# A last stage in seven turns, an attention sort of the edges alone, an operand of the count in PSUM, and later sort turns beside the experts

## What was changed

1. `mix_experts` now has the gathers of the nodes' sums (they stood at the end of `attend`) and works out the gates in seven turns of 14 tiles, each but the first in the middle of the mixing of the tiles before. Three experts of a tile are added by TensorE, and one by VectorE; before it was two and two.
2. Attention's sorter sorts the 131,072 edges (1,024 keys on a partition). The 12,544 keys of the loops and the filling are made in descending order in the other half of the tile, and 20 steps of a merge over 2,048 keys a partition join the two.
3. In the second graph layer the numbers 0 to 127 that the one-hot operand compares with lie in a PSUM bank. The ring of banks for the products goes from 7 to 6 there.
4. The transposes of the first sort beside the eight experts are placed by `FILL` 0.9 of TensorE's order instead of 0.8.

```diff
-E_FREE, G_FREE = 11, 11
+E_FREE, G_FREE = 11, 10
...
+def merge_steps(free):
+    yield "swap", 1 << free
+    yield "turn", free + 8
+    for j in range(6, -1, -1):
+        yield "swap", 1 << j
+    for j in range(free - 1, 6, -1):
+        yield "swap", 1 << j
+    yield "turn", free + 8
+    for j in range(6, -1, -1):
+        yield "swap", 1 << j
...
+    def width(self, i):
+        return 1 << self.free if i < self.joint else self.n
...
             @block.gpsimd
             def _(pool):
-                for v in (high, low):
-                    nc.gpsimd.iota(v[:, GCH:GREC], pattern=[[P, TILES]], base=0, channel_multiplier=1).then_inc(filled, 1)
-                    nc.gpsimd.memset(v[:, GREC:w.n], NPAD).then_inc(filled, 1)
+                nc.gpsimd.iota(own, pattern=[[-1, m]], base=m * P - 1, channel_multiplier=-m).then_inc(filled, 1)
...
-        NB = BANKS - 1 if tally else BANKS
+        NB = BANKS - 2 if tally else BANKS
...
+                if tally:
+                    nc.vector.tensor_copy(iota_ps[:, 0:P], k.iota[:, :]).then_inc(iota_done, 1)
...
-                        nc.vector.tensor_tensor(hot[:, g % 2, 0:n, :, :], bc(bc(k.iota[:, :], 2, 1), n, 1), bc(tally.fields[:, at:at + n, :], P, 3),
+                        nc.vector.tensor_tensor(hot[:, g % 2, 0:n, :, :], bc(bc(iota_ps[:, 0:P], 2, 1), n, 1), bc(tally.fields[:, at:at + n, :], P, 3),
                                                 ALU.is_equal).then_inc(hot_done, 1)
...
-FILL = 0.8
+FILL = 0.9
...
-                for t in range(TILES):
-                    pool.indirect_dma_start(out=nodes[:, t, :], out_offset=None, in_=res, in_offset=at(last_i[:, t:t + 1])).then_inc(nodes_in, 16)
-                pool.wait_ge(nodes_in, TILES * 16)
...
+    W, T, E, M = HEADS * GEXP, TILES, GEXP, 2 * GROUP
+    S, TURNS = W + HEADS, TILES // M
...
+            @block.gpsimd
+            def _(pool):
+                for t in range(T):
+                    pool.indirect_dma_start(out=nodes[:, t, :], out_offset=None, in_=res,
+                                            in_offset=bass.IndirectOffsetOnAxis(ap=last_i[:, t:t + 1], axis=0)).then_inc(nodes_in[t // M], 16)
...
                     if t >= R:
-                        pe.wait_ge(taken, t - R + 1)
+                        pe.wait_ge(mixed, t - R + 1)
                     out = sum_ps[t % R][:, 0:D]
                     nc.tensor.matmul(out, k.ident[:, :], rows[g % XB][:, j, :], start=True, stop=False)
                     pe.wait_ge(drawn, t + 1)
-                    for n in range(2):
-                        ins = nc.tensor.matmul(out, diag[t % R][:, n, :], made[g % YB][:, j, (n + 2) * D:(n + 3) * D], start=False, stop=n == 1)
+                    for n in range(1, E):
+                        ins = nc.tensor.matmul(out, diag[t % R][:, n - 1, :], made[g % YB][:, j, n * D:(n + 1) * D], start=False, stop=n == E - 1)
                     ins.then_inc(summed, 1)
...
+                gates(0)
                 for t in range(T):
                     g, j = t // GROUP, t % GROUP
-                    whole, y = rows[g % XB][:, j, :], made[g % YB]
+                    if t % M == GROUP and t // M + 1 < TURNS:
+                        gates(t // M + 1)
                     dve.wait_ge(summed, t + 1)
-                    nc.vector.scalar_tensor_tensor(whole, y[:, j, 0:D], gate[:, t, 0:1], sum_ps[t % R][:, 0:D], ALU.mult, ALU.add).then_inc(taken, 1)
-                    dve.wait_ge(taken, t + 1)
-                    nc.vector.scalar_tensor_tensor(whole, y[:, j, D:2 * D], gate[:, t, 1:2], whole, ALU.mult, ALU.add).then_inc(mixed, 1)
+                    nc.vector.scalar_tensor_tensor(rows[g % XB][:, j, :], made[g % YB][:, j, 0:D], gate[:, t, 0:1], sum_ps[t % R][:, 0:D],
+                                                   ALU.mult, ALU.add).then_inc(mixed, 1)
```

More of the change, by code:

```diff
@@ L389, in sort_steps, with __init__ @@
                 yield "swap", 1 << j
+def merge_steps(free):
[8 more added lines that the diff above has]
+        yield "swap", 1 << j
 class Sorter:
-    def __init__(self, s, free, weighted):
-        self.free, self.n, self.weighted = free, 1 << free, weighted
-        self.pieces = self.n // 512 * (2 if weighted else 1)
+    def __init__(self, s, free, weighted, joined=False):
+        self.free, self.n, self.weighted = free, (2 if joined else 1) << free, weighted
         self.key = [s.sb(f"key{h}", [P, self.n], F32) for h in range(2)]
@@ L407, in __init__, with pieces @@
         self.steps = list(sort_steps(free))
+        self.joint = len(self.steps)
+        if joined:
+            self.steps += merge_steps(free)
         self.links, self.swaps, self.turns = [0], [0], [0]
-        for step, by in self.steps:
-            made = {"flip": 2 if 1 < by <= free else 1, "turn": self.pieces, "swap": 5 if weighted else 2}[step]
+        for i, (step, by) in enumerate(self.steps):
+            made = {"flip": 2 if 1 < by <= free else 1, "turn": self.pieces(i), "swap": 5 if weighted else 2}[step]
             self.links.append(self.links[-1] + made)
             self.swaps.append(self.swaps[-1] + (step == "swap"))
-            self.turns.append(self.turns[-1] + (step == "turn"))
+            self.turns.append(self.turns[-1] + (self.pieces(i) if step == "turn" else 0))
     def phase(self, phase):
         return self.steps.index(("flip", phase)) if phase <= self.free + 7 else len(self.steps)
+    def width(self, i):
+        return 1 << self.free if i < self.joint else self.n
+    def pieces(self, i):
+        return self.width(i) // 512 * (2 if self.weighted else 1)
     def piece(self, q):
@@ L463, in sort_on_vector @@
 def sort_on_vector(nc, dve, w, first, last, ps):
-    n, sign = w.n, w.sign
+    sign = w.sign
     link = Chain(dve, w.chain, w.links[first])
@@ L468, in sort_on_vector @@
         step, by = w.steps[i]
-        side = w.swaps[i] % 2
-        key = w.key[side]
+        side, n = w.swaps[i] % 2, w.width(i)
+        key = w.key[side][:, 0:n]
         if step == "flip" and by == 1:
@@ L483, in sort_on_vector @@
         elif step == "turn":
-            for q in range(w.pieces):
+            for q in range(w.pieces(i)):
                 is_key, at = w.piece(q)
-                dve.wait_ge(w.turned, w.turns[i] * w.pieces + q + 1)
+                dve.wait_ge(w.turned, w.turns[i] + q + 1)
                 link(nc.vector.tensor_copy((key if is_key else w.pay)[:, at], ps[q % 2]))
         else:
-            a, b = (v[:, :].rearrange("p (m h d) -> p m h d", h=2, d=by) for v in (key, w.key[1 - side]))
+            a, b = (v[:, :].rearrange("p (m h d) -> p m h d", h=2, d=by) for v in (key, w.key[1 - side][:, 0:n]))
             if w.weighted:
@@ L566, in pack_attention @@
         packed, filled, chain = s.sem("packed"), s.sem("filled"), s.sem("chain")
-        high, low = (v[:, :].bitcast(I32) for v in w.key)
+        m = 1 << w.free
+        assert GCH == m
+        high, low = (v[:, 0:m].bitcast(I32) for v in w.key)
+        own, spare = (w.key[h][:, m:2 * m].bitcast(I32) for h in (w.swaps[w.joint] % 2, 1 - w.swaps[w.joint] % 2))
         with nc.Block() as block:
@@ L588, in _ @@
                 link(nc.vector.tensor_scalar(low[:, 0:GCH], low[:, 0:GCH], EDGE, None, ALU.bitwise_or))
-                dve.wait_ge(filled, 4)
+                dve.wait_ge(filled, 1)
+                link(nc.vector.tensor_scalar(own, own, float(NPAD), None, ALU.min))
+                link(nc.vector.tensor_scalar(spare, own, 15, OWN_BIAS, ALU.logical_shift_left, ALU.bitwise_or))
+                link(nc.vector.tensor_tensor(own, own, spare, ALU.bitwise_or))
                 link(nc.vector.tensor_scalar(high, high, 15, OWN_BIAS, ALU.logical_shift_left, ALU.bitwise_or))
@@ L681, in aggregate_edges @@
             hot, count_ps = s.sb("hot", [P, 2, COLS, 2, P], BF16), s.ps("count_ps", [P, 512])
-            hot_done, tallied, worded = s.sem("hot_done"), s.sem("tallied"), s.sem("worded")
+            iota_ps = s.ps("iota_ps", [P, 512])
+            hot_done, tallied, worded, iota_done = (s.sem(n) for n in ("hot_done", "tallied", "worded", "iota_done"))
             cols = lambda g: range(g * COLS, min((g + 1) * COLS, GCH))
@@ L715, in _ @@
                     sp.wait_ge(w.chain, w.links[-1])
-                    sp.dma_start(tally.words.rearrange("(p n) -> p n", p=P), w.key[w.swaps[-1] % 2][:, :].bitcast(I32)).then_inc(worded, 16)
+                    sp.dma_start(tally.words.rearrange("(h p n) -> p h n", h=2, p=P),
+                                 w.key[w.swaps[-1] % 2][:, :].bitcast(I32).rearrange("p (h n) -> p h n", h=2)).then_inc(worded, 16)
                     sp.wait_ge(worded, 16)
@@ L756, in _ @@
                         n, at = len(cols(g)), cols(g)[0]
-                        nc.vector.tensor_tensor(hot[:, g % 2, 0:n, :, :], bc(bc(k.iota[:, :], 2, 1), n, 1), bc(tally.fields[:, at:at + n, :], P, 3),
+                        if g == 0:
+                            dve.wait_ge(iota_done, 1)
```

(112 more changed lines are left out.)

7 lines of the change are left out of this document (3 added, 4 removed).

## The computation

```python
h = (x_flat @ W_gat).reshape(M, HEADS, NUM_EXPERTS)
src = jnp.concatenate([edge_index[0], loops])
dst = jnp.concatenate([edge_index[1], loops])
e = jax.nn.leaky_relu(a_src[src] + a_dst[dst], negative_slope=0.2)
ee = jnp.exp(e - e_max[dst])
alpha = ee / (denom[dst] + 1e-16)
agg = jax.ops.segment_sum(h[src] * alpha[:, :, None], dst, num_segments=M).reshape(M, 16) + b_gat
scores = _layernorm(agg, ln_gamma, ln_beta).reshape(M, HEADS, NUM_EXPERTS).mean(1)
topk_s, topk_i = jax.lax.top_k(scores, 2)
w = jax.nn.softmax(topk_s, axis=-1)
for ei in range(NUM_EXPERTS):
    g = jnp.where(topk_i == ei, w, 0.0).sum(-1)
    out = out + g[..., None] * (gelu(x @ W1[ei] + b1[ei]) @ W2[ei] + b2[ei])
```

## Baseline

| what | value |
| --- | --- |
| time, median of 3 runs | 9930.38 us |
| the profiled execution's own time | 9951.59 us |
| its span | 9949.8 us |
| busy share of PE, DVE, ACT, POOL | 60%, 49%, 37%, 51% |
| mean granted TensorE clock | 0.745 of full speed |
| DMA over the span | 817.62 MB, 82 GB/s |

### One profiled run, no edit

The page is one execution under the profiler, slowest core; times in us unless marked ns, Lnnn a source line. Parts: engine busy times, 40 slices in busy tenths (PEclk is TensorE's granted clock), DMA queues, the critical chain, the costliest instruction groups (busy, mean ns, idle before and its releaser), DMA issues. The chain is left out here.

```text
span 9949.8 us, 93763 instructions
## 1 busy us (share of the span) xinstructions
PE 6012.7 (60%) x21802; PEld 4404.4 (44%) x21802; DVE 4901.7 (49%) x8896; ACT 3691.8 (37%) x9714; POOL 5033.1 (51%) x4775
## 2 busy tenths in 40 slices
PE   4455555455579999335555555555566676666736
PEld 3333333333456666224344444444445455555535
DVE  5354555554679992665666666666511111111115
ACT  2455555555422222225555555553211121111212
POOL 3666666666432220436777766664534444444440
PEclk7677766767579999666777767777577787777867
DMA  4333333333311110533333323222511111111118
GB/s 130 91 101 102 101 101 101 93 90 92 106 57 47 47 47 26 142 120 87 90 90 87 89 84 87 85 86 71 153 33 40 38 39 37 39 40 38 41 27 311
DMA packets 533829, 817.62 MB, mean 82 GB/s; under 512 B 120035, under 2 KB 404824, under 8 KB 532984
## 3 DMA queue, kind: packets, MB, share of 16 engines
q0 software_dynamic: 200736, 454.79, 17.1%
q1 hardware_dynamic: 332572, 356.83, 11.2%
HBM read 606.33 MB, written 206.47 MB: 82 GB/s over the span
## 5 line engine op out<-in xcount | busy, mean ns | idle before, releaser
L775 PE MATMUL part<-rows,spread 128*128 x6656 | 2398.0, 517 | 2051.1 <-issue 988.4
L775 PEld LDWEIGHTS part<-rows,spread 128*128 128x128 f32 x6656 | 1611.4, 258 | 2765.4 <-issue 2498.4
L745 DVE TENSOR_TENSOR agg<-agg,part 128x256 f32 x3328 | 1402.1, 421 | 1979.5 <-issue 747.5
L728 POOL DMA_INDIRECT rows<-h,row x1568 | 1658.2, 1058 | 743.9 <-issue 457.6
L728 POOL DMA_INDIRECT rows<-f,row x1568 | 1559.6, 995 | 761.0 <-issue 451.9
L800 ACT ACTIVATE spread<-iota,place 128x128 f32<-128x128 f32 x3328 | 1016.4, 388 | 2259.4 <-PE part L775 1275.9
L1652 POOL DMA_INDIRECT rows<-gat,src x1122 | 1061.3, 946 | 1289.6 <-DVEq L1860 956.8
L1738 PE MATMUL y_ps<-w,hid 128*128 128x256 f32 x3136 | 875.5, 410 | 656.2 <-issue 651.3
L1876 DVE TENSOR_TENSOR y<-y_ps,b 128x512 f32<-128x512 f32 x196 | 135.6, 692 | 2010.5 <-DMA x<-x 1170.6
L806 ACT ACTIVATE spread<-spread,weight 128x128 f32<-128x128 f32 x3328 | 1017.7, 388 | 14.1 <-ACT spread L802 0.3
L1779 ACT ACTIVATE hid<-hid_ps,b 128x256 f32<-128x256 f32 x784 | 321.5, 471 | 1853.8 <-DMA x<-x 1251.5
(11 more groups left out here) (374 smaller groups left out, 6178.3 us busy)
## 6 DMA issues: line engine op xcount, KB each, us to landing
x<-x SPq DMA_DIRECT2D x56, 896.0 KB
expert_rows<-y SPq DMA_DIRECT2D x196, 256.0 KB
made<-expert_rows SPq DMA_DIRECT2D x14, 3584.0 KB
rows<-f,row POOLq DMA_INDIRECT x1568
rows<-h,row POOLq DMA_INDIRECT x1568
rows<-gat,src POOLq DMA_INDIRECT x1122
xbuf<-zero SPq DMA_DIRECT2D x128, 128.0 KB
x<-xbuf SPq DMA_DIRECT2D x32, 512.0 KB
```

What stands on the lines that cost most here:

```text
L728: pool.indirect_dma_start(out=rows[:, u, :], out_offset=None, in_=table, in_offset=bass.IndirectOffsetOnAxis(ap=q.row[:, c:c + 1], axis=0) ...
L745: nc.vector.tensor_tensor(sum_t, sum_t, part[:, p % NB, 0:D], ALU.add).then_inc(added, 1)
L775: nc.tensor.matmul(part[:, p % NB, 0:D], spread[:, p % (2 * BANKS), :], row_p, start=True, stop=True).then_inc(multiplied, 1)
```

## A guess before measuring

GpSimd's gathers were taken to bound the second graph layer, TensorE the eight experts, loads the last stage; savings of 190 + 25 + 90 = 305 us gave 9625 us, range 9520 to 9770.

## On the chip

New time over old: 1.0039, so close to no change.

The changed kernel takes 9988.23 us (median of 11 runs, 9959.61 to 10002.21). The kernel before takes 9944.56 us beside it (12 runs). The ratio is 1.0039, 95% interval 1.0026 to 1.0052: slower by 0.4%, where 3% faster was forecast.

What follows compares the result with a forecast made beforehand.

Steps and rivals of the forecast that it cites:

- Second graph layer, forecast 190 us saved: Second graph layer: 90 us off GpSimd's gathers plus 100 us off its waits for buffers, 190 us saved.
- I take 90 us off the gathers and 100 us off the 257 us of waits: Second graph layer: up to 175 us of gather time lost to the one-hot operand; waits from buffers TensorE and VectorE free late.
- The narrower sort: Second graph layer: VectorE's key steps, roughly 420 us in all, fall to about 240 us with narrower sorting and a wide merge.
- Last stage, forecast 90 us saved: Last stage: gathers, gates and mixing joined take 270 us in place of 360 us, 90 us saved.
- Joined, the loads start about 120 us earlier and bind: Last stage: loads no longer wait for 122 us of gathers run alone, and their 77 MB set the pace.
- TensorE's eight instructions a tile and some 10 us of gates in each turn: Last stage: TensorE's work grows from six to eight instructions a tile; each turn's gates stall it some 10 us.
- the 210 us of loads: Last stage: 77 MB of loads take 210 us at 368 GB/s.
- the forecast's 270 us: Last stage: time counted for gathers, gates and mixing together, in place of 360 us.
- Eight experts, forecast 25 us saved: Beside the eight experts: TensorE sets the end, and its waits at the sort's transposes shrink when these come later, 25 us.
- The prediction's way to the other side: Graph layer stays bound by gather issue and smaller rings, mixing gives nothing: near 10000 us; chance of slower 0.03.
- the smaller ring: Second graph layer: six banks should cost little; in the way to the other side, smaller rings bring 150 us of new waits.
- gates that starve the mixing: Last stage, in the way to the other side: the mixing, starved by its own gates, gives nothing.

## Looking back

### Why the prediction was wrong

**The main cause.** Two parts of the change let GpSimd issue indirect gathers in longer rows at full pace, one every 1.25 us, beside other engines, and those engines are then held up, by more than the change saves. In the last stage, in which 98 gathers in a row now run beside the mixing, the first seven tiles took 98.9 us; with a wait after every seven gathers they took 11.4 us and the kernel 9912.33 us instead of 9988.23 us. In the second graph layer the operand moved to PSUM stopped drawing out GpSimd's gathers; back in SBUF, with the same ring of six banks, the kernel took 9943.18 us. With the operand left in PSUM and a pause before every twelfth gather of the layer it took 9918.18 us, though only waits were added.

**Second graph layer, forecast 190 us saved, got 36 us longer.** The step that failed is "I take 90 us off the gathers and 100 us off the 257 us of waits". The first half came and more: the gathers' busy time fell by 142 us (1058 to 967 ns each), VectorE's sort got narrower as counted (477 to 293 us of work). But GpSimd's waits for free buffers did not fall, they rose to 449 us. I took GpSimd's delay behind VectorE's two-input operations for a loss, when it seems also to have worked as a pause for the other engines: by true waits alone the rows of gathers are shorter in the changed kernel than before (12 against 22 on average), but with gathers drawn out to over 1.6 us from start to start counted as pauses they are longer (9.9 against 7.6). With the numbers back in SBUF and the seventh bank back, the gathers took 184 us more, the waits for buffers 266 us less and the layer 66 us less. The Trainium skill, "GPSIMD Engine Reference", section "1. Specifications", says that GpSimd shares its interfaces to SBUF with VectorE, and that the two contend when a VectorE instruction has two SBUF inputs. The traces agree: with six banks a gather takes 1080 ns on average with the numbers in SBUF and 967 ns with them in PSUM. What that does to the layer only the runs showed.

**The narrower sort.** It was not undone alone. With the count's numbers in SBUF and seven banks, as before the change, the kernel differs from the one before by the sort, the joined last stage (31 us lost, by putting it back) and the later transposes (36 us saved, by the traces). It measured 0.9994 of the kernel before (0.9980 to 1.0009), 6 us less give or take 15, which leaves about nothing for the sort; by the traces its layer took 2365 us instead of 2394 us, not much more than the layer varies by itself (24 us). Of some 180 us of VectorE's work taken away, between 0 and 30 us came off the layer. What the step hoped for was there in part: GpSimd's waits for buffers fell from 257 to 182 us in this kernel, but its gathers took 43 us longer (1658 to 1701 us), and that took back more than half.

**Last stage, forecast 90 us saved, got 31 us longer.** The step that failed is "Joined, the loads start about 120 us earlier and bind", which takes the gathers beside the mixing as free. The loads did start early, and then lay finished: from 9652 to 9752 us the DMA engines were 12% busy at 22 GB/s. The gathers all but stopped the mixing. The second part of that step, TensorE's eight instructions a tile and some 10 us of gates in each turn, was sized well: after the gathers a turn of 14 tiles takes 37.6 us, 11.2 us of it gates. Seven turns make 263 us, so the 210 us of loads would not have bound. With pauses the stage took 308 us, a saving of 54 us over the kernel before, where 90 us were forecast: 54 us pass before the first tile is mixed, for which the forecast's 270 us had no term, and the mixing takes the other 253 us.

**Eight experts, forecast 25 us saved, 36 us measured** (1138 to 1102 us, from later transposes alone). Right: VectorE had 182 us to spare at the end, it has 87 us now, and TensorE's waits at the transposes are nearly gone. The term was somewhat small because I priced by the largest row of TensorE's waits (16.2 us); all its rows there together are 33.6 us before and 5.8 us after.

**The other side.** The prediction's way to the other side, near 10000 us, named the right two stages, but as causes the smaller ring and gates that starve the mixing. By the layer's length the ring is worth 12 us, within what the layer varies.

**What stays open.** Why a row of gathers holds up the others, and what in the chip is short, no run here shows. No run mends both stages at once, and fewer but wider gathers in place of these were not tried. Nor do the late adds, those that VectorE starts late though their product is finished and VectorE is free, give the layer's length by their sum (732 us in the changed kernel): a pause before every eighth gather brought it to 70 us and the layer to 2469 us, since the 195 pauses took 506 us, while a pause before every twelfth left it at 639 us and the layer took 2360 us.

### What to carry to other kernels

Before you lay a stretch of indirect gathers beside other work, look in the trace at what the other engines do once GpSimd has issued some ten in a row at full pace: if their simple hand-overs take microseconds, the gathers are not free, and a wait in the row can pay for itself (76 us in one place, 70 us in another here). A delay of one engine by another may be a pause that something else lives on, so price it by the stage's length and not by its own. And when a stage's length stays the same while its busiest engines lose 140 and 200 us of work, stop counting busy time and look for what the remaining gaps begin and end with.

### What was not expected of the hardware

Instructions that wait for nothing are held up as well. In attention, whose 34 gathers a block run beside the experts' products, TensorE's weight loads of one product, back to back otherwise, come up to 2.5 us apart late in a block. The kernel before, timeline of weight loads and gathers (the loads' idle time has no releaser):

```profile
8005.60 0.94 POOL L1652 DMA_INDIRECT rows<-gat,src  x1 [0.30 <-issue]
8006.46 0.29 PEld L1738 LDWEIGHTS y_ps<-w,hid 128*128 128x128 f32 x1 [1.80 <-issue]
8006.85 0.94 POOL L1652 DMA_INDIRECT rows<-gat,src  x1 [0.30 <-issue]
8007.87 0.29 PEld L1738 LDWEIGHTS y_ps<-w,hid 128*128 128x128 f32 x1 [1.13 <-issue]
8008.10 0.94 POOL L1652 DMA_INDIRECT rows<-gat,src  x1 [0.30 <-issue]
...
8019.76 0.28 PEld L1738 LDWEIGHTS y_ps<-w,hid 128*128 128x128 f32 x1 [2.52 <-issue]
```

Over attention in the changed kernel the mean gap before a weight load of the experts' products is 0.05 us while fewer than 8 gathers have been issued in a row, 0.03 us at 8 to 11, 0.6 us at 12 to 15, 1.3 us at 16 to 27 and 2.4 us at 28 to 33. These gathers move 96 bytes a row and those of the graph layers 1 KB, so it does not take large rows.

It is not made by the profiling either: the profiled executions took 9951.59 and 9997.2 us beside medians of 9944.56 and 9988.23 us, and the pauses took 76 us off the unprofiled time.
